# One tile's running sum: two products on TensorE, or two additions on VectorE and a row by DMA

## The edit

VectorE adds `dyp[1]` to `dyp[0]` when a tile is weighed (`summed`). For every tile but a sequence's last, VectorE also adds to row 0 of that sum the last row of the tile before (the bias for the first tile), in a one-row addition (`begin`); that row is brought from partition 127 to partition 0 by a DMA of 512 bytes that ScalarE issues after the copy to `hb`. `path_of` is then one product, and two for a sequence's last tile. It stands one half later in TensorE's order. With it the key rows `kk` of the attention are six transposes of `kT` in place of six products of `x1T` with the weights, in two groups of four and two that use only `psO`; GpSimd's addition `save_h` moves from the second tile to the fourth, and a part of the router's choice from the third to the fourth.

```diff
--- before.py
+++ after.py
@@ -118,6 +118,7 @@
         pk5 = sb("pk5", [P, 2, U], F32R)
         sg = nc.dram_tensor("path_rows", [KINDS, B * C, T * P], F32).ap()
         dyp = sb("dyp", [P, 2, 2, D])
+        carry = sb("carry", [P, D])
         hb = sb("hb", [P, 2, T, D])
 
         h1 = sb("h1", [P, T, D])
@@ -235,12 +236,12 @@
         p1_ready, a2_ready, c2_ready, p3_ready = sem("p1_ready"), sem("a2_ready"), sem("c2_ready"), sem("p3_ready")
         a3_ready, a3_hi, a3_lo = sem("a3_ready"), sem("a3_hi"), sem("a3_lo")
         pk_hi, pk_lo = sem("pk_hi"), sem("pk_lo")
-        main_done, weighed = sem("main_done"), sem("weighed")
-        path_sum, h_ready = sem("path_sum"), sem("h_ready")
+        main_done, weighed, summed = sem("main_done"), sem("weighed"), sem("summed")
+        path_sum, h_ready, carried, begun = sem("path_sum"), sem("h_ready"), sem("carried"), sem("begun")
         ch_setup = sem("ch_setup")
 
         h_saved, x1_ready, x1T_psum, x1T_ready = sem("h_saved"), sem("x1_ready"), sem("x1T_psum"), sem("x1T_ready")
-        k_psum, k_ready = sem("k_psum"), sem("k_ready")
+        k_psum, k_ready, kk_psum, kk_ready = sem("k_psum"), sem("k_ready"), sem("kk_psum"), sem("kk_ready")
         scores, negmax_ready, exp_ready = sem("scores"), sem("negmax_ready"), sem("exp_ready")
         pT_psum, pT_ready, pv_psum, attended = sem("pT_psum"), sem("pT_ready"), sem("pv_psum"), sem("attended")
         x2_ready = sem("x2_ready")
@@ -511,6 +512,9 @@
                         rows_ready(b - 3)
                         for m in range(2 if b < B + 2 else T):
                             scatter(b - 3, m)
+                    if i == 3 and att:
+                        after(pool, main_done, 2 * T * b + 7 if tok else 0)
+                        save_h(b - 1)
                     if this and s == 0:
                         pool.wait_ge(pk_lo, n + 1)
                         products3(n, 2)
@@ -519,8 +523,6 @@
                         pool.wait_ge(a3_lo, 2 * n + 1)
                         products2(n + 1, 0)
                         products2(n + 1, 1)
-                    if i == 1 and att:
-                        save_h(b - 1)
                     if ahead and s == 2:
                         products3(n + 1, 0)
                         products3(n + 1, 1)
@@ -599,6 +601,9 @@
                 if i == 0:
                     after(act, attended, NG * (b - 1))
                 a_.activation(hb[:, b % 2, i, :], psS[:, 0:P], ACT.Copy).then_inc(h_ready, 1)
+                if i < T - 2:
+                    act.wait_ge(h_ready, T * b + i + 1)
+                    act.dma_start(carry[0:1, :], hb[P - 1:P, b % 2, i, :]).then_inc(carried, 16)
 
             def norm_of(r, src, dst, at, tiles, done):
 
@@ -614,9 +619,13 @@
 
             def k_copy(a):
                 act.wait_ge(k_psum, a + 1)
-                a_.activation(kT[:], psW[:, 0:T * P], ACT.Copy)
-                a_.activation(kk[:, 4:6, :], psW[:, T * P:(T + 2) * P], ACT.Copy)
-                a_.activation(kk[:, 0:4, :], psO[:].rearrange("p (k e) -> p k e", e=D), ACT.Copy).then_inc(k_ready, 1)
+                a_.activation(kT[:], psW[:, 0:T * P], ACT.Copy).then_inc(k_ready, 1)
+
+            def kk_copy(a, h):
+                act.wait_ge(kk_psum, 2 * a + h + 1)
+                ks = (slice(0, 4), slice(4, T))[h]
+                a_.activation(kk[:, ks, :], psO[:, 0:(4, 2)[h] * D].rearrange("p (k e) -> p k e", e=D), ACT.Copy)\
+                    .then_inc(kk_ready, 1)
 
             def exp_of(a, gi):
                 act.wait_ge(negmax_ready, NG * a + gi + 1)
@@ -649,6 +658,10 @@
                         k_copy(a)
                     if i == 3 and fin:
                         x2T_copy(f, 0)
+                    if i == 3 and att:
+                        kk_copy(a, 0)
+                    if i == 4 and att:
+                        kk_copy(a, 1)
                     if prep and s == 0:
                         pk_upper(n, hh)
                     if i >= 4 and att:
@@ -659,8 +672,6 @@
                         norm_of(b - 1, hb[:, a % 2], x1, 0, range(T), x1_ready)
                     if i == 0 and att:
                         h_of(a, T - 1)
-                    if i > 0 and tok:
-                        h_of(b, i - 1)
                     if i == 2 and att:
                         x1T_copy(a)
                     if i == 2 and fin:
@@ -670,6 +681,8 @@
                         exp_of(a, i - 3)
                     if i == 3 and fin:
                         x2T_copy(f, 1)
+                    if i > 0 and tok:
+                        h_of(b, i - 1)
                     if i == 4 and fin:
                         router_exp(f)
 
@@ -823,6 +836,18 @@
                         dve.wait_ge(weighed, n0 + n - 1)
                         ins = d.scalar_tensor_tensor(part, blk, vl, part, ALU.mult, ALU.add)
                     ins.then_inc(weighed, 1)
+                if h == 1:
+                    dve.wait_ge(weighed, n0 + 2 * LH)
+                    d.scalar_tensor_tensor(dyp[:, i % 2, 0, :], dyp[:, i % 2, 0, :], 1.0, dyp[:, i % 2, 1, :],
+                                           ALU.mult, ALU.add).then_inc(summed, 1)
+
+            def begin(b, i):
+
+                dve.wait_ge(summed, T * b + i + 1)
+                row = dyp[0:1, i % 2, 0, :]
+                if i > 0:
+                    dve.wait_ge(carried, 16 * ((T - 2) * b + i))
+                d.tensor_tensor(row, row, carry[0:1, :] if i else bias0[0:1, :], ALU.add).then_inc(begun, 1)
 
             def var_of(b, att, fin):
 
@@ -975,6 +1000,8 @@
                     this, ahead = tok and n < UNITS, tok and n + 1 < UNITS
                     if i >= 2 and tok:
                         stats1(b, i - 2)
+                    if tok and i > 0:
+                        begin(b, i - 1)
                     if tok:
                         weigh(b, i, 0)
                     if i == 4 and fin:
@@ -1001,10 +1028,9 @@
                         attend(a, i - 4)
                     if tok:
                         weigh(b, i, 1)
-                    if i == 2 and 3 <= b:
+                    if i == 3 and 3 <= b:
                         router_probs(b - 3, link)
                         choose(link, 0)
-                    if i == 3 and 3 <= b:
                         choices(link)
                     if i == 4 and 3 <= b:
                         ranks(b - 3)
@@ -1026,6 +1052,7 @@
             a3_lower(0, 0, 1)
             level2(1, 1)
 
+            dve.wait_ge(ld, 16 * 4)
             body(0, True, False, False)
             body(1, True, True, False)
             link = None
@@ -1166,13 +1193,16 @@
 
             def path_of(b, i):
 
-                pe.wait_ge(weighed, 2 * LH * (T * b + i + 1))
+                if i < T - 1:
+                    pe.wait_ge(begun, (T - 1) * b + i + 1)
+                else:
+                    pe.wait_ge(summed, T * b + T)
                 after(pe, h_ready, T * b + i)
                 o = psS[:, 0:P]
-                t_.matmul(o, upto[:], dyp[:, i % 2, 0, :], start=True, stop=False)
-                t_.matmul(o, upto[:], dyp[:, i % 2, 1, :], start=False, stop=False)
-                left, right = (ones[:], bias0[:]) if i == 0 else (last_row[:], hb[:, b % 2, i - 1, :])
-                t_.matmul(o, left, right, start=False, stop=True).then_inc(path_sum, 1)
+                ins = t_.matmul(o, upto[:], dyp[:, i % 2, 0, :], start=True, stop=(i < T - 1))
+                if i == T - 1:
+                    ins = t_.matmul(o, last_row[:], hb[:, b % 2, i - 1, :], start=False, stop=True)
+                ins.then_inc(path_sum, 1)
 
             def x1T_of(a):
                 pe.wait_ge(x1_ready, a + 1)
@@ -1183,13 +1213,19 @@
 
             def k_of(a):
                 pe.wait_ge(x1T_ready, a + 1)
-                after(pe, attended, NG * a)
                 t_.matmul(psW[:, 0:512], waT[:], x1T[:, 0:512], start=True, stop=True)
-                t_.matmul(psW[:, 512:768], waT[:], x1T[:, 512:768], start=True, stop=True)
-                for i in range(T):
-                    o = psO[:, i * D:(i + 1) * D] if i < 4 else psW[:, (i + 2) * D:(i + 3) * D]
-                    ins = t_.matmul(o, x1T[:, i * P:(i + 1) * P], waT[:], start=True, stop=True)
+                ins = t_.matmul(psW[:, 512:768], waT[:], x1T[:, 512:768], start=True, stop=True)
                 ins.then_inc(k_psum, 1)
+
+            def kT_of(a, h):
+                if h == 0:
+                    pe.wait_ge(k_ready, a + 1)
+                    after(pe, attended, NG * a)
+                else:
+                    pe.wait_ge(kk_ready, 2 * a + 1)
+                for k in (range(4), range(4, T))[h]:
+                    ins = t_.transpose(psO[:, k % 4 * D:(k % 4 + 1) * D], kT[:, k * P:(k + 1) * P], ident[:])
+                ins.then_inc(kk_psum, 1)
 
             def scores_of(a, gi):
                 if gi == 0:
@@ -1217,7 +1253,9 @@
 
             def pv_of(a, gi):
```

(12 more changed lines are left out.)

## What the kernel has to compute

```python
def step(levels, v):                       # scan over the 749 increments
    ...                                    # levels grow by outer products with v
    sig = jnp.concatenate(new, axis=-1)
    return (tuple(new), sig)
h = sigs @ W.T + b                         # token layer

K = jnp.einsum('bnd,ed->bne', x, W)        # attention on x = layernorm(h)
attn = jax.nn.softmax(jnp.einsum('bqd,bkd->bqk', x, K) + mask, axis=-1)
h = h + x + jnp.einsum('bqk,bkd->bqd', attn, K)

h = h + ffn(layernorm(h))                  # router, top 2 of 16 experts, gelu
```

## Where the time went without the edit

| | before |
|---|---|
| median of 3 runs (1618.6 to 1620.01) | 1619.77 us |
| profiled execution: time / span | 1619.65 / 1617.4 us |
| busy over the span: PE, DVE, ACT, POOL | 86%, 72%, 38%, 59% |
| 500 to 800 us: closing products of a half (L1164), two per tile | 59 |
| 500 to 800 us: idle of PE before L1172, put down to DVE `dyp` | 4.7 us, 5 times |
| 500 to 800 us: idle of DVE before L821, put down to PE `psM` | 10.0 us, 15 times |
| DMA `vk<-path_rows`, 384 KB, median from issue to landing | 5.3 us |

### One profiled run, no edit

The page is one execution under the profiler, slowest core; times in us unless marked ns, Lnnn a source line. Parts: engine busy times, 40 slices in busy tenths (PEclk is TensorE's granted clock), DMA queues, the critical chain, the costliest instruction groups (busy, mean ns, idle before and its releaser), DMA issues. The chain is left out here.

```text
span 1617.4 us, 30949 instructions
## 1 busy us (share of the span) xinstructions
PE 1395.7 (86%) x8791; PEld 1226.3 (76%) x8792; DVE 1160.8 (72%) x3417; ACT 620.7 (38%) x1543; POOL 956.5 (59%) x836
## 2 busy tenths in 40 slices
PE   0599999999999999999998999650998998898980
PEld 0488888888888888888887888540997888888880
DVE  3776778988988988989989986443665665565650
ACT  2123333323323323324323333320675665565650
POOL 2653434764764764764755752325676777777774
PEclk9999999999999999999999999865899999999995
DMA  7631221231222222322323210513344444444442
GB/s 207 190 80 43 74 65 49 83 88 48 86 76 58 88 64 69 89 57 74 91 53 78 81 41 20 160 30 104 54 73 59 66 66 61 62 66 63 66 61 26
DMA packets 115409, 119.99 MB, mean 74 GB/s; under 512 B 15758, under 2 KB 106091, under 8 KB 115179
## 3 DMA queue, kind: packets, MB, share of 16 engines
q1 hardware_dynamic: 74554, 84.50, 19.4%
q0 software_dynamic: 37664, 27.29, 11.9%
q10 hardware_dynamic: 3088, 6.98, 1.3%
HBM read 80.14 MB, written 38.58 MB: 73 GB/s over the span
## 5 line engine op out<-in xcount | busy, mean ns | idle before, releaser
L553 POOL DMA_INDIRECT out<-yr,destu x218 | 347.3, 1593 | 136.9 <-issue 68.8
L1159 PE MATMUL psM<-w4h,a3l 128*128 128x512 f32 x768 | 315.0, 410 | 47.2 <-DVE a3l L807 47.2
L1159 PE MATMUL psM<-w4h,a3h 128*128 128x512 f32 x768 | 301.2, 392 | 0.0
L1159 PE MATMUL psM<-w4l,a3h 128*128 128x512 f32 x768 | 300.0, 391 | 0.0
L493 POOL DMA_INDIRECT sorted_x<-xrow,posu x192 | 215.8, 1124 | 56.9 <-issue 54.4
L479 POOL TENSOR_TENSOR p<-c,vk 128x384 f32<-128x384 f32 x128 | 132.3, 1033 | 173.4 <-DVE pk L789 104.2
L1159 PEld LDWEIGHTS psM<-w4h,a3l 128*128 128x128 f32 x768 | 145.1, 189 | 72.9 <-issue 47.6
L1323 PE MATMUL psM<-xTh,a3l 128*128 128x256 f32 x436 | 135.5, 311 | 43.7 <-DVE xTl L1080 41.9
L824 DVE SCALAR_TENSOR_TENSOR dyp<-psM,v_all,dyp 128x128 f32<-128x128 f32 x576 | 165.3, 343 | 8.3 <-PE psM L1164 7.2
L708 ACT ACTIVATE hTc<-psM,biasc 128x256 f32<-128x256 f32 x436 | 170.2, 478 | 0.0
L1159 PEld LDWEIGHTS psM<-w4h,a3h 128*128 128x128 f32 x768 | 144.5, 188 | 32.4
(11 more groups left out here) (228 smaller groups left out, 3050.8 us busy)
## 6 DMA issues: line engine op xcount, KB each, us to landing
vk<-path_rows SPq DMA_DIRECT2D x64, 384.0 KB, 5.3
xg<-sorted_x SPq DMA_DIRECT2D x112, 132.0 KB
w_all<-w SPq DMA_DIRECT2D x2, 4096.0 KB, 15.9
vj<-path_rows SPq DMA_DIRECT2D x32, 192.0 KB
b1i<-path_rows SPq DMA_DIRECT2D x64, 96.0 KB
g1i<-path_rows SPq DMA_DIRECT2D x64, 96.0 KB
a1i<-path_rows SPq DMA_DIRECT2D x64, 96.0 KB
out<-h SPq DMA_DIRECT2D x16, 320.0 KB
```

Of the source, the lines that this page charges most:

```text
L553: g.indirect_dma_start(out=out, out_offset=bass.IndirectOffsetOnAxis(ap=destu[:, k, s:s + 1], axis=0), in_=yr[:, k, s * D:(s + 1) * D], in ...
L1159: t_.matmul(o, left, right[:, q, cols], start=first, stop=False)
```

## Forecast, written ahead of the run

TensorE was taken to bound the token stage, VectorE close behind: a 4.1 us ceiling per body, partly eaten by 2.6 us of VectorE work, 1.5 us returned, left 2.4 us in sixteen bodies, 38 us: 1582 us, range 1560 to 1606.

## Measured

About level: a run takes 0.36% less time than it did.

The changed kernel took 1613.95 us (median of 20 runs), the kernel before 1619.72 us (20 runs): a ratio of 0.9964, with a 95% interval of 0.9953 to 0.9975. It is 5.8 us faster where 38 us were forecast. The profiled execution has a span of 1611.2 us.

What follows compares the result with a forecast made beforehand.

Steps and rivals of the forecast that it cites:

- the price of VectorE's new work: Token stage, VectorE: six full additions at about 0.27 us and five one-row additions at some 0.2, 2.6 us per body.
- The work taken from TensorE: Token stage: 11 running-sum products of 0.22 us fewer, 2.4 us per body; key products made transposes, 0.7 us.
- The moves: Token stage: product a half later ends a 0.93 us wait per body; transposes save 0.7 us; `save_h` returns about 1.5.
- Moving `save_h`: Token stage: taking this GpSimd addition away from VectorE's 4.25 us subtraction should return about 1.5 us per body.
- The feared way to the slow side: Token stage: row's DMA behind 384 KB loads, VectorE stands at four additions per body, 1640 us; chance of slower 0.09.
- the DMA mostly hidden: Token stage: the row's DMA runs while VectorE still weighs a half and does other work; no size given.
- The expert stage untouched: Expert stage, after the token stage: the change was expected to leave it as it was.

## Looking back

### Why the prediction was wrong

The main cause: the additions that the change gives to VectorE (the sum of the two partial sums in each tile, and a one-row addition in five of six) take both operands from SBUF, and such an instruction stood until a product of GpSimd, or a whole run of them, was over. The sum took 1.38 us in the mean over the whole kernel (0.29 at the least, 4.48 at the most), and 91 of the 96 ended 0.14 to 0.16 us after the end of a GpSimd instruction. That made VectorE the engine that sets the pace of the token stage, and what TensorE saved became idle time. With GpSimd's products cut to a quarter in both kernels the sum took 0.32 us, and the change was worth 53.2 us (1600.5 to 1547.3) where it is worth 5.8 us with them whole.

**The step that failed** was the price of VectorE's new work. The forecast took the sum at 0.27 us, from weighings of the same size, and the one-row addition at 0.2, together 2.6 us per sequence. Measured were 6 x 1.50 and 5 x 0.50 us, 11.5 us per sequence. Counted net it is less, as part of the waiting was taken over from other instructions: VectorE was busy some 50 us per sequence with everything of the change but these additions, and some 58 with them (581.8 and 659.1 us of 700, at 60.4 and 61.6 us per sequence), so the new work cost about 8 us where 2.6 were forecast. The weighings were the wrong pattern: they read one operand from PSUM, and kept their pace of 0.28 us while GpSimd was at work. The right one was at hand in the kernel before: VectorE's subtraction for `a3l` that took 4.25 us where its like took 0.93 has two SBUF operands, as the sum has. The forecast named GpSimd as its cause, then counted only what would get better. With an instruction of the sum's size put in its place that reads one operand from PSUM (`dyp[1]` is then left out of the running sum), that instruction took 0.34 us, and the kernel 1591.9 us.

By the Trainium skill, page "SBUF — State Buffer", section "Who interferes with whom", a VectorE instruction with two SBUF inputs contends with a GpSimd instruction that reads SBUF, and one with at most one SBUF input, outside the two-port modes, does not. The trace agrees on both sides: the sum took 0.29 us with no GpSimd product beside it and 0.44 to 4.48 us with one, and the instruction with a PSUM operand 0.34 us either way.

**The work taken from TensorE** was sized rightly. 176 products at 0.223 us are 39.2 us, and 0.7 us per sequence for the key rows makes some 50; 53.2 us came out where VectorE had room, that is with GpSimd's products cut in both kernels, 50.8 of them in the token stage.

**The moves** (the running sum's products one half later, the transposes, `save_h` and the router's choice later) came out near the forecast in size, and in part by other ways. Forecast were a wait of 0.93 us and 0.7 us of products per sequence, 26 us in all; with the moves alone the kernel took 1594.1 us, 25.6 us less than before. But the token stage was only 20.7 us shorter (958.9 to 938.2 us). TensorE's waits of 13.6 us in 700 for the partial sum were gone, and 7.6 us of waits for the router's rows, which ScalarE normalises, had come. Some 3.5 us more came from the expert stage, of which the forecast expected nothing, so that the total of 26 us is partly luck. Moving `save_h` was to give VectorE 1.5 us per sequence, and there the forecast was low. The subtraction's total in 700 us fell from 78.2 to 59.7 us, 1.6 per sequence; all of VectorE's busy time fell from some 54 (616.0 of 700, at 61.5 us per sequence) to some 50 us per sequence.

**So the two parts that the change is named for lost 20 us.** Beside the 1594.1 us of the moves, the sum alone gave 1594.7 us and the row's way alone 1595.2, although they take 96 and 80 products (21 and 18 us) from TensorE; with both it was 1614.0. With the moves alone VectorE waited 74.8 us in 700 for TensorE's products of the halves. With the sum it waited 12.2 us and was busy 186 us of 200; with both it waited 2.9. From there less work on TensorE gave nothing, and the row's additions, 28 us of VectorE in 700, lengthened the stage by 18.6 us. That VectorE's total is the reason is read from these waits.

**The feared way to the slow side**, VectorE standing for the row's DMA, was no more than a small part of the change: 6.6 us in 700 us. The forecast had the DMA mostly hidden; that held in the changed kernel, but with the sum left to TensorE these waits were 31.1 us. With GpSimd's products cut they were 22.1 us, and TensorE was busy all the time from 200 to 800 us. So they cost nothing where VectorE has room; what they cost where it has none was not tried.

**The expert stage untouched:** nearly. From the last half's closing product to the end the profiles have 595.1 us before, with GpSimd's products whole or cut, 590.6 after, and 589.5 to 592.3 in the other kernels that have the moves. This belongs to the moves and wasn't isolated.

What stays open: 45 us lie between the changed kernel with the PSUM operand in the sum's place (1591.9) and the one with GpSimd's products cut (1547.3), so the sum's own wait is only a part of what GpSimd's products cost here. Part of the rest is the wait moved on: the one-row addition of the bias took 0.92 us after the change, 2.06 with the PSUM operand, 2.59 with the sum left to TensorE, and 0.30 with GpSimd's products cut. With the PSUM operand VectorE also waited 27.2 us in 700 for the row's DMA and 8.1 us for GpSimd's products themselves. These were not taken apart. Nor was it tried to place the sum where GpSimd is idle.

### What to carry to other kernels

Before work goes to VectorE, look up where its operands lie and what GpSimd does at that moment: the price of an instruction with two SBUF operands is that of the nearest one of its kind beside GpSimd, not that of an equally large one that reads PSUM. An engine busy 89% is not 11% free: part of what counts as busy can be waiting that moves to the next instruction, and here VectorE gave no more room once it was busy 93%. And take a change apart before judging it: here the moves beside it gave 25 us, and the two parts it is named for lost 20.

### What the runs showed of the hardware

- An addition of one row of 128 numbers took 3.20 us on VectorE while four products of GpSimd went by, and 0.26 us at the least. Its size said nothing of its time.
- A sum with two SBUF operands that overlapped a GpSimd product or addition ended 0.14 to 0.16 us after the end of one, 91 times of 91. One of the same size with a PSUM operand took 0.337 to 0.345 us, 96 times of 96, with GpSimd at work beside 90 of them.
- A meeting can last several GpSimd instructions. The sum of 589.36 us began in the second of four products and ended 0.16 us after the fourth, though other sums got through after one (1.02 us at 599.55). What decides this the traces don't show.
- Six transposes of 128x128 float32 took TensorE 0.57 us from start to start, six products 1.3.
